# Context transposes of the next batch gathered in head 0, token transposes a slot sooner, and the order of the run-in

**Profiler page.** The page is one execution under the profiler, slowest core; times in us unless marked ns, Lnnn a source line. Parts: engine busy times, 40 slices in busy tenths (PEclk is TensorE's granted clock), DMA queues, the critical chain, the costliest instruction groups (busy, mean ns, idle before and its releaser), DMA issues.

```text
span 1955.0 us, 41324 instructions
## 1 busy us (share of the span) xinstructions
PE 1853.3 (95%) x13346; PEld 1294.0 (66%) x13346; DVE 1472.9 (75%) x3264; ACT 1355.7 (69%) x1970; POOL 1016.2 (52%) x1555
## 2 busy tenths in 40 slices
PE   6799999999999999999999999999999999978998
PEld 3467677666766676766766676667666777655665
DVE  5778878887888877887888778887888778855334
ACT  5777777777777777777777777777777777743332
POOL 3356754666466744675466545664566455413003
PEclk9999999999999999999999999999999999999999
DMA  5499999999999999999999999999999999977113
GB/s 189 139 200 229 217 209 219 223 228 202 227 209 234 201 230 204 232 222 198 219 228 211 216 211 223 223 209 227 199 230 204 196 236 239 230 161 295 47 57 97
DMA packets 929519, 399.29 MB, mean 204 GB/s; under 512 B 874768, under 2 KB 902560, under 8 KB 928160
## 3 DMA queue, kind: packets, MB, share of 16 engines
q1 hardware_dynamic: 919136, 364.18, 89.2%
q0 software_dynamic: 10176, 32.51, 5.4%
HBM read 153.30 MB, written 25.20 MB: 91 GB/s over the span
## 4 chain that ended last, share of the span: by engine, by line
PE 79%; DVE 6%; issue 4%; POOL 4%; ACT 2%; SPq 2%; DMA 1%; DVEq 0%; POOLq 0%; ACTq 0%
PE bank L352 17%; PE bank L353 16%; PE bank L354 16%; PE score_banks L352 9%; PE score_banks L354 9%; PE score_banks L353 8%; POOL pq_lo L680 3%; DVE sp L1480 3%; PE bank L915 2%; SPq L511 1%; ACT pq_hi L1221 1%; DMA rk_bcast<-keys_inverse_norms 1%; DVE ht_lo L1672 1%; SPq L505 1%; PE bank L856 1%
## 5 line engine op out<-in xcount | busy, mean ns | idle before, releaser
L1480 DVE CUSTOM_DVE_ANT_0 sp<-score_banks,rk_bcast 128x802 f32<-128x802 f32 (+1 forms) x512 | 507.1, 990 | 244.4 <-PE score_banks L354 229.7
L680 POOL TENSOR_TENSOR pq_lo<-sp,pq_hi 128x1601 f16<-128x1601 f32 x128 | 415.1, 3243 | 513.7 <-ACT pq_hi L1221 513.7
L352 PE MATMUL bank<-pt_hi,ctx_hi 128*128 128x256 f16 (+1 forms) x1664 | 453.5, 273 | 11.1 <-issue 10.6
L354 PE MATMUL bank<-pt_hi,ctx_lo 128*128 128x256 f16 (+1 forms) x1664 | 453.3, 272 | 0.0
L353 PE MATMUL bank<-pt_lo,ctx_hi 128*128 128x256 f16 (+1 forms) x1664 | 453.1, 272 | 0.0
L1214 ACT ACTIVATE sp<-sp,nbias,rq 128x1601 f32<-128x1601 f32 x256 | 439.5, 1717 | 9.4 <-DVE nbias L1490 8.5
L1163 ACT ACTIVATE k_sq<-bank 128x512 f32<-128x512 f32 (+1 forms) x416 | 247.8, 597 | 268.1 <-PE bank L354 241.1
L1221 ACT ACTIVATE pq_hi<-sp 128x1601 f16<-128x1601 f32 x256 | 393.4, 1537 | 51.8 <-DMA pt_lo<-pq_lo 49.3
L352 PE MATMUL score_banks<-ctxt_hi,qp_hi 128*128 128x401 f16 (+1 forms) x1024 | 342.5, 334 | 21.5 <-DVE mx L1480 21.5
L353 PE MATMUL score_banks<-ctxt_lo,qp_hi 128*128 128x401 f16 (+1 forms) x1024 | 341.1, 333 | 0.0
L354 PE MATMUL score_banks<-ctxt_hi,qp_lo 128*128 128x401 f16 (+1 forms) x1024 | 340.9, 333 | 0.0
(11 more groups left out here) (286 smaller groups left out, 3151.3 us busy)
## 6 DMA issues: line engine op xcount, KB each, us to landing
rk_bcast<-keys_inverse_norms SPq DMA_DIRECT2D x128, 800.5 KB, 5.7
split_weights<-w POOLq DMA_DIRECT2D x54, 256.0 KB, 5.6
w<-split_weights SPq DMA_DIRECT2D x8, 1536.0 KB, 17.6
w_f<-_L_ffn_gate_up_proj_dram POOLq DMA_DIRECT2D x32, 256.0 KB, 6.2
ctx_f<-in_ctx_dram SPq DMA_DIRECT2D x8, 768.0 KB
pt_hi<-pq_hi SPq DMA_TRANSPOSE x256, 5.7
pt_lo<-pq_lo SPq DMA_TRANSPOSE x256, 5.2
w_f<-in_L_ffn_down_proj_dram POOLq DMA_DIRECT2D x16, 256.0 KB, 5.9
```

Source lines behind the costliest of these rows:

```text
L352: pe.matmul(ps, lhs[0], rhs[0], start=start, stop=False)
L354: return pe.matmul(ps, lhs[1], rhs[0], start=False, stop=stop)
L680: pool.tensor_tensor(pq_lo[0][:, 0:KV], SP[u][0][:, :], pq_hi[0][:, 0:KV], ALU.subtract).then_inc(s_lo0, 1)
L1480: dve.tensor_tensor_reduce(two(SP[u][q]), ps, two(RK[u]), 1.0, NEG, ALU.mult, ALU.max, mx2[:, q, j % 2:j % 2 + 1]).then_inc(s_scd, 1)
```

**Timings so far.**

| what | value |
|---|---|
| time, median of 3 runs | 1959.16 us (1957.65 to 1959.73) |
| profiled execution | 1956.73 us, span 1955.0 us |
| PE busy | 1853.3 us (95%) |
| DVE busy | 1472.9 us (75%) |
| ACT busy | 1355.7 us (69%) |
| POOL busy | 1016.2 us (52%) |
| mean granted TensorE clock | 0.996 of full speed |
| PE in the chain that ended last | 79% |

**Task.**

```python
q = rmsnorm((layernorm(x) @ Wq).reshape(B, Sq, H, D), gq)
k = rmsnorm((ctx @ Wk).reshape(B, Skv, H, D), gk)
v = (ctx @ Wv).reshape(B, Skv, H, D)
attn = softmax(einsum('bqhd,bkhd->bhqk', q, k) / sqrt(D))
x = x + tanh(g_xattn) * (einsum('bhqk,bkhd->bqhd', attn, v).reshape(B, Sq, H * D) @ Wo)
# second layer: top-1 of 8 experts and a shared expert, on layernorm(x)
x = x + tanh(g_ffn) * (shared + routed)
```

**Change tried.** C1, C2 and C3 of the next batch move from heads 4, 8 and 11 to slots 2, 3 and 4 of head 0. In head 12 X0 moves from slot 4 to slot 3, behind J2 and J3. In the run-in, GpSimd does the roots of batch 0 after the first quarter of `wk_lo` and the constants, and the other three quarters after the roots; X0 stands last in the lead; early key tiles and the second batch's C1 to C3 are spread anew.

```diff
-    RING = [["", "C0", "", "", ""]] + [["K0", "K1", "K2", "K3", ""] for _ in range(12)] + [[""] * 5 for _ in range(3)]
-    for c, h, slot in ((1, 4, 2), (2, 8, 1), (3, 11, 2)):
-        RING[h][slot] = f"C{c} " + RING[h][slot]
-    RING[12] = ["K0 K1", "K2 K3", "J0 J1", "J2 J3", "X0"]
+    RING = [["", "C0", "C1", "C2", "C3"]] + [["K0", "K1", "K2", "K3", ""] for _ in range(12)] + [[""] * 5 for _ in range(3)]
+    RING[12] = ["K0 K1", "K2 K3", "J0 J1", "J2 J3 X0", ""]
...
-    EARLY_KEYS = [(-3, 0, 2), (-3, 1, 4), (-3, 2, 3), (-2, 1, 4), (-2, 2, 3), (-2, 3, 3), (-1, 1, 4), (-1, 2, 3), (-1, 3, 3),
-                  (0, 0, 3), (0, 1, 2), (0, 2, 3), (0, 3, 2)]
-    SECOND_KEYS = ["C0", "", "K0 K1", "K2 K3", ""]
+    EARLY_KEYS = [(-3, 0, 2), (-3, 1, 4), (-3, 2, 3), (-3, 3, 3), (-2, 1, 4), (-2, 2, 3), (-2, 3, 3), (-1, 1, 4), (-1, 2, 3), (-1, 3, 3),
+                  (0, 0, 2), (0, 1, 2), (0, 2, 2), (0, 3, 1)]
+    SECOND_KEYS = ["C0", "C1", "K0 K1", "K2 K3", ""]
+    THIRD_KEYS = ["K0", "K1 C2", "K2", "K3 C3", ""]
...
-    LEAD_STEPS = "C0 C1 K0 K1 K2 K3 C2 K4 K5 K6 K7 C3 K8 K9 K10 X0 K11 K12"
+    LEAD_STEPS = "C0 C1 K0 K1 K2 K3 C2 K4 K5 K6 K7 C3 K8 K9 K10 K11 K12 X0"
...
-            for i in range(4):
+            def key_weights_lo(i):
                 cols, half_cols = slice(i * 512, (i + 1) * 512), slice(i % 2 * 512, (i % 2 + 1) * 512)
                 pool.wait_ge(w_hi_s, i + 1)
                 pool.tensor_tensor(wk_lo[:, cols], stage_wk[i // 2][:, half_cols], wk_hi[:, cols], ALU.subtract
                                    ).then_inc(w_split, 1)
+            key_weights_lo(0)
...
             token_roots(0)
+            for i in range(1, 4):
+                key_weights_lo(i)
             split_wq(0)
             key_norms(0, 0)
             periods(period)
```

More of the change, by code:

```diff
@@ L147, in flamingo_layer @@
         for slot in range(5):
-            for step in ([""] * 5, SECOND_KEYS, RING[2])[n][slot].split():
+            for step in ([""] * 5, SECOND_KEYS, THIRD_KEYS)[n][slot].split():
                 kind, i = step[0], int(step[1:])
@@ L426, in use_of @@
                        b * (NKT * 4) + (t * 4 + i) if kind == "K" else None)
-        CTX_USED = [(0, 0), (4, 1), (8, 2), (11, 3)]
+        CTX_USED = [(0, 0), (0, 1), (0, 2), (0, 3)]
         def ctx_use(b, c):
```

**Effect.** The edit saved 0.51% of the run time.

| | before | after |
|---|---|---|
| time, median of 11 runs | 1960.88 us (1957.65 to 1970.57) | 1952.54 us (1943.94 to 1960.33) |
| ratio | | 0.9949, 95% interval 0.9932 to 0.9966 |
| profiled execution | 1956.73 us, span 1955.0 us | 1960.33 us, span 1958.6 us |
| PE busy | 1853.3 us | 1859.5 us |
| mean granted TensorE clock | 0.996 | 0.992 |

The kernel is 0.5% faster, about 10 us by the ratio. The executions of the new kernel differ by 16 us among themselves, and the one that was profiled is the longest of the eleven, while the one of before was shorter than all eleven timed. So the two spans, put side by side, show the wrong sign; waits and lengths of single heads have to be compared instead.

What follows compares the result with a forecast made beforehand. It took TensorE, 95% busy in attention, to set the pace. Waits of 12.1 + 7.0 us plus 3 us of run-in, 22 us less a third, left about 14 us: 1945 us, 8 times in 10 between 1936 and 1955.

Steps and rivals of the forecast that it cites:

- Its gain before anything is taken back: Whole kernel: 22 us, from up to 19.1 us of TensorE waits in attention and 3 us in the run-in.
- its three terms: TensorE waits removed: 12.1 us for context transposes and 7.0 us for normalised tokens in attention; 3 us gained in the run-in.
- VectorE's low halves of the context transposes (ctxt_lo): Attention: TensorE's 13 waits, 12.1 us, come from ring order and should go with transposes alone in head 0's ring.
- The low half of the normalised tokens (xnt_lo): Attention, next batch's head 0 query: X0 one slot sooner puts other work between them, removing 7.0 us in 7 waits.
- The run-in: Before X0: GpSimd's roots, ahead of key weight halves, done near 19 us; 3 us gained of TensorE's 3.40 us idle.
- the give-back: Whole kernel: a third of 22 us lost to X0's bank queue, a longer head 0 and score waits on mx.
- The strongest case against: J2, J3, X0 in one slot and head 0 transposes cost 1.7 us in 14 heads, 24 us: about 1970; slower 0.07.

**Why the time fell by half a per cent, and not by more.**

The main cause of the gain is the move of the context transposes C1 to C3 from heads 4, 8 and 11 into head 0. Alone it made the kernel 0.55% faster (1950.41 against 1961.46 us, ratio 0.9945, interval 0.9923 to 0.9967), as much as the whole change (0.9949). The main reason why it is not 1.2% is the DMA: with the inverse norms' broadcast cut from 800 to 32 KB per head, so that it and the DMA transposes of the softmax weights land in time, the same change in order is worth 24.2 us (1948.02 to 1923.86 us) in place of 10. Some 14 us of the gain are returned as waits for late transfers.

The prediction said 1945 us, 14 us under the 1959.16 us measured first, and a range of 1936 to 1955. 1952.54 us lies in it, and the direction is right; by the ratio the gain is 10 us. Its gain before anything is taken back, 22 us, is close to the 24.2 us that show when no transfer is late, but partly by luck: two of its three terms were too small and one too large. Point by point (the length of a head is the time from VectorE's first scaling of its scores to that of the next head's):

- VectorE's low halves of the context transposes (ctxt_lo) held TensorE 12.1 us in 13 waits. That this comes from sharing a slot and a bank with key tiles, and goes when the transposes fill head 0, was right: no such wait is left, and head 4 went from 14.70 to 12.93 us. The term was a little too small. With all transfers in time, heads 4, 8 and 11 lost 3.4 us per batch; 0.9 of it, the transposes' own time on TensorE, came back in heads 0 and 1, which together grew by 1.0 us. That leaves 2.4 us per batch, over 14 us in six batches, where the waits as shown are 1.9 us per batch. The rest fits what the waits' rows leave out: in head 11 the key tile started 1.22 us after the work ahead of it with the wait and 0.37 us without, 0.85 us for a wait shown as 0.72.
- The low half of the normalised tokens (xnt_lo) held TensorE 7.0 us in 7 waits. That these waits would go was right, that they are a gain of 7.0 us was wrong. The token transposes X0, moved alone, shortened head 12 by 0.2 us per batch. The prediction named the reason among the things that take back (X0 queues behind the key tiles J2 and J3 for its bank) but left it in a lump; it alone costs 4.0 us in 7 waits, and of the 0.4 us per batch that remain only about half reach the length of a head. The term is 1.5 us at best, not 7. With the full broadcast even that is lost: both kernels with X0 moved have a head 15 of 11.6 us, those without it 10.7 to 10.8, in part because the broadcast for the next batch's first head lands late (VectorE waited 8.5 us for broadcasts with X0 moved alone, 3.0 us before).
- The run-in was right in part. GpSimd's roots start at 14.77 us in place of 20.70 and end near 19, as forecast, X0 no longer waits, and the run-in's part alone gives 3.5 us up to batch 1 and a ratio of 0.9979 (0.9964 to 0.9994), for a term of 3 us. But the first scaling of scores comes only 0.3 us sooner there. Most of the 3.5 us appear in head 0 of batch 0, which holds 7 key tiles in place of 10 and fell from 17.21 to 12.04 us; of this new spread of the early key tiles the prediction said nothing. Free of late transfers, the stretch up to batch 1 is 8.0 us shorter for the whole change.
- The step that failed is the give-back. It was set at a third of 22 us, some 7, and laid to X0's bank, to a longer head 0 and to TensorE's waits for VectorE's maximum of the scores (mx). Those last did grow, from 18.3 to 21.7 us, but to 20.5 us also where the full 24.2 us came through. What took the gain back was on no list: waits of TensorE for the softmax weights' DMA transposes rose from 6.5 to 23.4 us, VectorE's for the broadcast from 3.0 to 7.8 us, and both fell to none with the thin broadcast. The profile of before had the sign of it, ScalarE waiting 44.7 us in 42 waits for the transposed low halves (pt_lo), and DMA engines at nine tenths or more in nearly all slices of attention; the prediction looked only at what TensorE waited for.
- The profiled execution of the new kernel was the slowest of its eleven, so its waits are above the usual. In it two stalls, of 2.09 and 2.21 us, were followed by matmuls at half clock (0.42 for 0.27 us); the first of these heads was 3.9 us longer for 2.09 us of wait. After the other 22 waits the clock stayed at full speed.
- The strongest case against, a slower kernel by J2, J3 and X0 in one slot, fell: X0's wait is 0.6 us, not 1.7, and head 12 became shorter.

The profiled execution of the changed kernel took 1960.33 us, more than that of before (1956.73 us). That is the scatter of late transfers (1943.94 to 1960.33 us over 11 executions, against 1921.74 to 1925.43 over 5 with the thin broadcast) and no property of the order.

Three things stay open. Which part of the change makes the transfers later was not tested with the rest in place. The traces point at X0: with the context transposes moved alone ScalarE waited 46.5 us for pt_lo, with X0 moved alone 58.4 us, with everything 74.6 us, against 44.7 us before; and the parts measured alone, 11 us and 3 to 4 us, add up to more than the whole. But these are single executions, and X0 alone has one timed run (1961.41 beside 1961.40 us). A kernel with the whole change and X0 left in its old slot was not run. Second, how the broadcast's bytes delay the transposes: on the DMA engines or in line behind it. Its place among the issues and the 0.9 us that its issue takes are the same in the thin kernels, so those are not it. Third, how much of the run-in's gain the roots give and how much the key tiles.

**What to carry to other kernels.**

When the busiest engine shows small waits for a neighbour that shares a buffer ring, move the shared work into periods in which that ring is empty: the work itself takes as long there, but the waits go, and they can be worth more than their rows show. Do not count a wait as gained before asking what the engine will wait for next (X0's bank gave back 4.0 of 7.0 us). Before counting a gain in full, look for a second resource just under the limit (here a DMA queue for which another engine already waited 45 us), since it takes back what the first gives. With noise of that size, compare lengths of single periods, most of which repeat to 0.02 us, look at all of them and not only at those that were to change, and use a variant that unloads the second resource to see the whole effect.

**What the runs showed of the hardware.**

- The time that a DMA transpose holds the issuing queue depends on the traffic: between 150 and 1700 us, 2.3 us on average and up to 7.2 us in the full kernels, 1.7 to 1.8 us on average and at most 4.9 us when the broadcast beside them has 32 KB for 800. The median landing time fell from 5.9 and 5.3 us to 4.1 and 4.2 us. Issuing the broadcast itself took 0.9 us with either size.
- 768 KB less per head made the kernel of before 0.7% faster (ratio 0.9928, 0.9905 to 0.9951) and the changed one more (1923.86 for 1952.54 us), with 4 to 6 us between the fastest and slowest of 5 or 6 runs in place of 13 to 16 in 11.
- Waits of 2.09 and 2.21 us at an otherwise steady TensorE were followed here by a granted clock of 0.50 in place of 1.00 for a stretch of some 3 us.
- Matmuls of 512 columns start 0.22 us apart, while each row shows 0.38 us (444.12, 444.33 and 444.55 us in head 11). A wait is shown from the end of the row ahead of it, so it is shown shorter than the time it costs: 0.72 for 0.85 us.
